# One column in 28 of the second pass's gather fetched row by row from SyncE and ScalarE

**Trace summary.** How to read it: one execution, slowest core, us unless ns; L and a number is a source line. 1 busy time by engine, 2 the same in 40 slices (tenths; PEclk the granted TensorE clock), 3 DMA queues, 4 the chain that set the end, 5 groups by cost and what they waited for, 6 DMA issues and landing times. The chain is left out here.

```text
span 7848.0 us, 64862 instructions
## 1 busy us (share of the span) xinstructions
PE 1239.4 (16%) x5571; PEld 1009.5 (13%) x5571; DVE 3430.9 (44%) x9405; ACT 789.6 (10%) x2379; POOL 5632.1 (72%) x5920
## 2 busy tenths in 40 slices
PE   0000271000000000140000000000033333333336
PEld 0000140000000000130000000000033333333333
DVE  9995696444444444473222222222233333333332
ACT  0000272111111111120000000000000000000001
POOL 6887534777777777636777777777667777777776
PEclk9997696555555555575555555555555555555555
DMA  1002002333333333312222222222122222222221
GB/s 55 14 18 54 19 0 86 129 130 128 129 130 128 130 128 129 111 37 60 53 52 52 52 53 52 52 52 53 24 73 66 66 65 65 65 65 66 66 65 43
DMA packets 369616, 552.97 MB, mean 70 GB/s; under 512 B 119437, under 2 KB 219917, under 8 KB 367952
## 3 DMA queue, kind: packets, MB, share of 16 engines
q1 hardware_dynamic: 198162, 364.93, 12.5%
q0 software_dynamic: 171136, 186.18, 12.1%
q10 hardware_dynamic: 288, 1.57, 0.1%
HBM read 218.74 MB, written 330.35 MB: 70 GB/s over the span
## 5 line engine op out<-in xcount | busy, mean ns | idle before, releaser
L1672 POOL DMA_INDIRECT G<-htab,win x1568 | 1481.5, 945 | 602.1 <-issue 475.7
L1372 POOL DMA_INDIRECT G<-htab,win x1568 | 1515.3, 966 | 530.4 <-issue 330.6
L1772 POOL DMA_INDIRECT G<-htab,win x1568 | 1484.1, 946 | 478.8 <-issue 392.4
L1786 PE MATMUL bank<-We,attr 33*128 33x64 f32 x3136 | 764.4, 422 | 1378.4 <-DMA attr<-attrT 1376.7
L1786 PEld LDWEIGHTS bank<-We,attr 33*128 33x128 f32 x3136 | 696.8, 325 | 1446.0 <-issue 819.9
L1813 DVE TENSOR_TENSOR D<-G,bank 128x256 f32<-128x256 f32 x392 | 165.1, 421 | 1172.6 <-DMA G<-htab,win 1168.2
L1306 PE MATMUL bank<-ident,Wo 128*128 128x128 f32 (+1 forms) x4 | 1.4, 414 | 4082.3 <-PEq L1363 2045.0
L1682 DVE COPY win<-row_src 128x4 int32 (+1 forms) x396 | 68.0, 172 | 1263.5 <-DMA G<-htab,win 1263.5
L1405 DVE SCALAR_TENSOR_TENSOR Wo<-Wo,gate_dst,G 128x128 f32<-128x128 f32 x1568 | 546.1, 348 | 19.2
L1409 DVE SCALAR_TENSOR_TENSOR Wo<-Wo,gate_max,G 128x128 f32<-128x128 f32 x1568 | 540.0, 344 | 0.0
L1693 DVE SCALAR_TENSOR_TENSOR Wo<-Wo,gate_src,G 128x64 f32<-128x64 f32 x1568 | 450.0, 287 | 182.3
(11 more groups left out here) (314 smaller groups left out, 2971.6 us busy)
## 6 DMA issues: line engine op xcount, KB each, us to landing
r<-Wo SPq DMA_DIRECT2D x392, 512.0 KB, 2.8
r<-Wo SPq DMA_DIRECT2D x784, 128.0 KB, 1.8
G<-htab,win POOLq DMA_INDIRECT x4704, 2.5
attr<-attrT SPq DMA_DIRECT2D x392, 64.0 KB, 2.0
htab<-HY SPq DMA_DIRECT2D x6, 1568.0 KB, 5.2
type_sums<-HY SPq DMA_DIRECT2D x1, 6272.0 KB, 18.1
R<-r,win POOLq DMA_INDIRECT x294, 2.5
X<-x SPq DMA_DIRECT2D x1, 3136.0 KB, 19.8
```

The lines of the kernel that those rows point to most:

```text
L1372: pool.indirect_dma_start(G[:, g, k, F:2 * F], None, htab[0], bass.IndirectOffsetOnAxis(win[:, g, k:k + 1], 0)).then_inc(gathered[g], 16)
L1672: pool.indirect_dma_start(G[:, g, k, :], None, htab[1], bass.IndirectOffsetOnAxis(win[:, g, k:k + 1], 0)).then_inc(gathered[g], 16)
L1772: pool.indirect_dma_start(G[:, g, k, :], None, htab[2], bass.IndirectOffsetOnAxis(win[:, g, k:k + 1], 0)).then_inc(gathered[g], 16)
L1786: mm = pe.matmul(bank[b][:, k * F:k * F + F], attr[:, b, k * P:k * P + P], We[:, :], start=True, stop=True)
```

**Timings so far.**

| what | value |
|---|---|
| median of 3 runs | 7850.6 us (7848.95 to 7858.94) |
| the profiled execution, its own time | 7849.78 us |
| span of that execution in the profile | 7848.0 us |
| GpSimd busy, whole span | 5632.1 us (72%) |
| second pass, first to last gather | 3558.9 to 5516.9 us |
| GpSimd busy in that stretch | 1480.54 us |
| VectorE busy in that stretch | 515.56 us |
| ScalarE busy in that stretch | 0.00 us |
| mean busy share of the 16 DMA engines there | 0.21 |

**Task.**

```python
h = jnp.maximum(_layernorm(x, axis=-1), 0.0)
x = x + _L2_gnn_ref(h, edge_index)

def _L2_gnn_ref(x, edge_index):
    dst, src = (edge_index[0], edge_index[1])
    msgs = x[src]
    return jax.ops.segment_sum(msgs, dst, num_segments=x.shape[0])
```

**Patch.** The second pass is cut into 56 segments of 28 columns, seven groups each, with seven groups in flight in place of four. GpSimd gathers 27 columns of a segment. The 128 rows of the last column go to `GR`, which has two buffers, as 128 single transfers of one row (256 bytes): rows 0 to 55 by SyncE, eight behind each store of a group, and rows 56 to 127 by ScalarE, in three batches of 24. At the start the node numbers of these columns are transposed by TensorE, copied by ScalarE and stored to `side_list`; from there the two engines load them into registers, eight or 24 at a time, and address the transfers with them. VectorE reads `GR` in place of `G` for the last column of each segment.

```diff
@@ -39,6 +39,11 @@
 GRP = 4
 PAR = BODY // GRP
 ITERS = TILES // BODY
+SIDE = 28
+SEG = SIDE // GRP
+N_SIDE = TILES // SIDE
+BY_SP = 56
+BY_ACT_Q = P - BY_SP
 KEYS = NT * REL
 KH = KEYS // 2
 LANE = 1 << 11
...
@@ -65,12 +70,12 @@
         eng.wait_ge(s, value)
 
 
-def at(i, g):
-
-    return i + g // PAR, g % PAR
-
-
-def pipeline(eng, *stages):
+def at(i, g, par):
+
+    return i + g // par, g % par
+
+
+def pipeline(eng, *stages, par=PAR, iters=ITERS):
 
 
 
@@ -80,16 +85,16 @@
         if first:
             for g in range(depth):
                 for j in range(g + 1):
-                    stages[j](*at(0, g - j))
-        for g in range(PAR):
+                    stages[j](*at(0, g - j, par))
+        for g in range(par):
             for j, stage in enumerate(stages):
-                if not (last and g + depth - j >= PAR):
-                    stage(*at(i, g + depth - j))
+                if not (last and g + depth - j >= par):
+                    stage(*at(i, g + depth - j, par))
 
     body(0, first=True)
-    with eng.Fori(1, ITERS - 1) as i:
+    with eng.Fori(1, iters - 1) as i:
         body(i)
-    body(ITERS - 1, last=True)
+    body(iters - 1, last=True)
 
 
 def chunks(eng, one):
...
@@ -218,7 +224,8 @@
         ldx, ldi, cst, prep = sem("ldx"), sem("ldi"), sem("cst"), sem("prep")
 
 
-        pool_passed, pe_passed, sp_passed = sem("pool_passed"), sem("pe_passed"), sem("sp_passed")
+        pool_passed, pe_passed, sp_passed, act_passed = (
+            sem("pool_passed"), sem("pe_passed"), sem("sp_passed"), sem("act_passed"))
         weights = ExitStack()
         w_00, w_11, w_20, b_parts = (weights.enter_context(nc.sbuf_tensor(n, [P, 2 * REL * F], BF16))
                                      for n in ("w_00", "w_11", "w_20", "b_parts"))
...
@@ -1651,63 +1658,123 @@
 
         def sum_edges():
 
+
+
             win_ready, gathered, sum_done, sent = (
-                sem("se_win"), sems("se_gathered", PAR), sem("se_sum"), sems("se_sent", 2))
+                sem("se_win"), sems("se_gathered", SEG), sem("se_sum"), sems("se_sent", 2))
+            side_f_done, side_pe, side_i_done, side_kept = (
+                sem("se_side_f"), sem("se_side_pe"), sem("se_side_i"), sem("se_side_kept"))
+            rows_sp, rows_act = sems("se_rows_sp", 2), sems("se_rows_act", 2)
             with ExitStack() as st:
                 def tmp(name, shape, dt=FP32):
                     return st.enter_context(nc.sbuf_tensor(unique(name), shape, dt))
-                win = tmp("win", [P, PAR, GRP], I32)
-                G = tmp("G", [P, PAR, GRP, F])
+                win = tmp("win", [P, SEG, GRP], I32)
+                G = tmp("G", [P, SEG, GRP, F])
+                GR = tmp("GR", [P, 2, F])
                 Wo = tmp("Wo", [P, 2, GRP, F])
+                side_f = tmp("side_f", [P, N_SIDE])
+                side_i = tmp("side_i", [N_SIDE, P], I32)
                 out_v = r2.rearrange("(p t) f -> p t f", p=P)
+                side_v = side_list.rearrange("s p -> (s p)")
+
+                def rows(eng, regs, s, first, b, landed):
+
+                    eng.load(regs, side_v[bass.ds(s * P + first, len(regs))].unsqueeze(0))
+                    for j, reg in enumerate(regs):
+                        p = first + j
+                        node = eng.snap(reg, min_val=0, max_val=NPAD - 1)
+                        eng.dma_start(GR[p:p + 1, b, :], htab[1][bass.ds(node, 1), :]).then_inc(landed, 16)
+
                 with nc.Block() as block:
                     @block.gpsimd
                     def _(pool):
                         def gather(i, g):
-                            n = i * PAR + g
+                            n, r = i * (2 * SEG) + g, g % SEG
                             pool.wait_ge(win_ready, n + 1)
-                            wait(pool, sum_done, (n - PAR) * GRP + GRP + 1)
+                            wait(pool, sum_done, (n - SEG) * GRP + GRP + 1)
                             pool.sem_inc(pool_passed, 1)
-                            for k in range(GRP):
+                            for k in range(GRP - (r == SEG - 1)):
                                 pool.indirect_dma_start(
-                                    G[:, g, k, :], None, htab[1], bass.IndirectOffsetOnAxis(win[:, g, k:k + 1], 0)).then_inc(gathered[g], 16)
-                        pipeline(pool, gather)
+                                    G[:, r, k, :], None, htab[1], bass.IndirectOffsetOnAxis(win[:, r, k:k + 1], 0)
+                                    ).then_inc(gathered[r], 16)
+                        pipeline(pool, gather, par=2 * SEG, iters=N_SIDE // 2)
+
+                    @block.tensor
+                    def _(pe):
+                        pe.wait_ge(side_f_done, 1)
+                        pe.transpose(bank[0][0:N_SIDE, 0:P], side_f[:, :], ident[:, :]).then_inc(side_pe, 1)
+
+                    @block.scalar
+                    def _(act):
+                        act.wait_ge(side_pe, 1)
+                        act.activation(side_i[:, :], bank[0][0:N_SIDE, 0:P], ACT.Copy).then_inc(side_i_done, 1)
+                        act.wait_ge(side_kept, 16)
+                        regs = [act.alloc_register(f"row_act{j}") for j in range(24)]
+
+                        def one(j, b):
+                            s = j * 2 + b
+                            wait(act, sum_done, (s - 1) * SIDE + 1)
+                            act.sem_inc(act_passed, 1)
+                            for first in range(BY_SP, P, len(regs)):
+                                rows(act, regs, s, first, b, rows_act[b])
+
+                        for b in range(2):
+                            one(0, b)
+                        with act.Fori(1, N_SIDE // 2) as j:
+                            for b in range(2):
+                                one(j, b)
 
                     @block.vector
                     def _(dve):
 
                         dve.memset(Wo[:, 1, GRP - 1, :], 0.0).then_inc(sum_done, 1)
-
-                        def sources(n, g):
-                            dve.tensor_copy(win[:, g, :], by_src["row"][:, bass.ds(n * GRP, GRP)]
+                        dve.tensor_copy(side_f[:, :], by_src["row"][:, SIDE - 1:TILES:SIDE]).then_inc(side_f_done, 1)
+
+                        def sources(n, r):
+                            dve.tensor_copy(win[:, r, :], by_src["row"][:, bass.ds(n * GRP, GRP)]
                                             ).then_inc(win_ready, 1)
 
                         def runs(i, g):
-                            n, b = i * PAR + g, g % 2
-                            dve.wait_ge(gathered[g], i * (GRP * 16) + GRP * 16)
-                            wait(dve, sent[b], (i * 2 + g // 2) * 16)
-                            sources(n + PAR, g)
+                            n, b, q, r = i * (2 * SEG) + g, g % 2, g // SEG, g % SEG
+                            of_side = r == SEG - 1
+                            each = (GRP - of_side) * 16
+                            dve.wait_ge(gathered[r], (i * 2 + q) * each + each)
+                            if of_side:
+                                dve.wait_ge(rows_sp[q], i * (BY_SP * 16) + BY_SP * 16)
+                                dve.wait_ge(rows_act[q], i * (BY_ACT_Q * 16) + BY_ACT_Q * 16)
+                            wait(dve, sent[b], (i * SEG + g // 2) * 16)
+                            sources(n + SEG, r)
                             for k in range(GRP):
                                 before = Wo[:, b, k - 1, :] if k else Wo[:, 1 - b, GRP - 1, :]
+                                row = GR[:, q, :] if of_side and k == GRP - 1 else G[:, r, k, :]
                                 dve.wait_ge(sum_done, n * GRP + k + 1)
                                 dve.scalar_tensor_tensor(Wo[:, b, k, :], before,
-                                                         by_src["gate"][:, bass.ds(n * GRP + k, 1)], G[:, g, k, :],
+                                                         by_src["gate"][:, bass.ds(n * GRP + k, 1)], row,
                                                          ALU.mult, ALU.add).then_inc(sum_done, 1)
 
-                        for g in range(PAR):
-                            sources(g, g)
-                        pipeline(dve, runs)
+                        for r in range(SEG):
+                            sources(r, r)
+                        pipeline(dve, runs, par=2 * SEG, iters=N_SIDE // 2)
 
                     @block.sync
                     def _(sp):
+                        regs = [sp.alloc_register(f"row_sp{j}") for j in range(BY_SP // SEG)]
+                        sp.wait_ge(side_i_done, 1)
+                        sp.dma_start(side_list, side_i[:, :]).then_inc(side_kept, 16)
+                        sp.wait_ge(side_kept, 16)
+                        for c in range(SEG):
+                            rows(sp, regs, 0, c * len(regs), 0, rows_sp[0])
+
                         def store(i, g):
-                            n, b = i * PAR + g, g % 2
```

(12 more changed lines are left out.)

**Estimate beforehand.** The prediction took GpSimd's chain of gathers to bound the second pass: 7850.6 us, less 70 for gathers taken off, plus 3 for the list's set-up, about 7784, rounded up to 7788 us for dearer gathers; range 7775 to 8290.

**After the run.** The kernel now needs 8.5% more time.

The kernel takes 8522.1 us with the change (median, 8517.4 to 8525.4) against 7852.3 us before: a ratio of 1.0851, 95% interval 1.0838 to 1.0865. The profiled execution took 8517.44 us, with a span of 8515.7 us. Nearly all of the added time lies in the second pass: from its first to its last gather it lasted 1958.0 us before and lasts 2617.5 us now, 659.5 us more. Divided by its 56 segments of 28 columns that is 46.7 us a segment, against 35.0 us before. (This is the mean of the pass; within SyncE's loop, which holds 52 of the segments, one takes 47.8 us.)

A forecast was written before the change was run, and what follows sets the result against it.

The forecast's parts named there:

- GpSimd's gathers bound the pass: Second pass: GpSimd's chain of gathers, 1.25 us apart, sets the pace; 56 fewer gathers save 70 us.
- SyncE and ScalarE have 33.7 us a segment: Second pass: each engine's new work must fit into the 33.7 us that 27 gathers last, against 35.0 us before.
- A single-row transfer costs 0.40 us of its engine: Second pass: at 0.40 us a transfer, SyncE needs 25 us for 63 and ScalarE 29 us for 72 per segment.
- A register load is one round trip: Second pass: loads fit as one round trip each, seven of 1.2 us on SyncE, three of 1.6 us on ScalarE.
- The double buffer hides the latency of the loads: Second pass: the double buffer was to hide the register loads' latency; no separate time was added for it.
- The way to slower: Second pass: registers load singly, 0.17 us each; ScalarE paces at 41 us a segment, about 8190 us; chance of slower 0.44.
- Transfers issued on both queues together cost ScalarE more: ScalarE's issues: two transfers issued together on both queues cost 1.75 against 1.14 us, pushing towards slower.

**Why the prediction was wrong.**

The kernel became 8.5% slower (8522 against 7852 us; 95% interval of the ratio 1.0838 to 1.0865). The main cause: SyncE needs 46.7 us of its own instructions for each segment of 28 columns (one of the pass's 56 parts, with seven stores and 56 single-row transfers by SyncE), and 2.4 of every 6.55 us of them go to register loads that stop it from issuing. GpSimd could do the segment's 27 gathers in 33.7 us, but it must wait for VectorE, which waits for SyncE's stores (1941.3 us), and SyncE itself waits for nobody. With the loads inside the pass taken out on both engines and every single-row transfer left in (with old row numbers), the kernel took 7779.1 us, 0.9% faster than before the change.

The prediction point by point:

- *GpSimd's gathers bound the pass, and taking 56 of them saves 56 x 1.25 = 70 us.* Right, as long as nobody else is slower: without the loads the gathers came 1.25 us apart again and the kernel was 71.8 us faster than before (7779.1 against 7850.9 us).
- *SyncE and ScalarE have 33.7 us a segment.* Right, and it was the test to make. With one column in 56 taken from GpSimd, the same work had 68.7 us to fit in, and the kernel took 7814.5 us, 36 us less than before, where 28 x 1.25 = 35 us were to be had.
- *A single-row transfer costs 0.40 us of its engine.* Nearly right: 0.42 us on SyncE and 0.38 us on ScalarE. But SyncE's share was put at 25 us a segment with each store counted as one more such transfer; where the loads were gone and nothing was waited for, a store with its eight rows took 4.10 us, 28.7 us a segment. That left 5 us for the loads, not 8.6.
- *A register load is one round trip that fits into 1.2 us on SyncE and 1.6 us on ScalarE.* This is the step that failed. No row of the profile before had such a load, and the prediction filled the hole with what would just fit. A load at an address that the loop computes is two loads, first the list's address, then the numbers: 1.05 + 1.08 us for eight registers on SyncE, 1.14 + 2.83 us for 24 on ScalarE, about 2.4 and 4.1 us with the address arithmetic. Seven times 2.4 us and 29 us of rows and stores are 46 us on SyncE; three times 4.1 us and some 28 us of rows, with half a loop's turn, are near 42 us on ScalarE. Neither fits into 33.7 us.
- *The double buffer hides the latency of the loads.* It hides the time until rows are there, not the time in which an engine that waits for its registers issues nothing; here that time was the cost.
- *The way to slower: registers come in one by one, at half an issue (0.17 us) each, and ScalarE becomes the pace with 41 us a segment, 8190 us.* The way was the right one, its parts were not. A load does get longer with each register: four take 0.66 us and eight 1.08 us on SyncE, 24 take 2.83 us on ScalarE, which is 0.11 us for each and 0.2 us besides. The address load on top was not thought of. And SyncE, not ScalarE, was the slower: with ScalarE's loads alone taken out the time stayed (8526.7 us), with SyncE's alone it fell to 8263.8 us, and only there ScalarE paced, at 41.6 us. That this is near the 41 us that the prediction had named is luck: 0.17 us a register was too much, and the missing address load made up for it (12.2 us forecast for the three loads, 3 x 4.1 us measured). With SyncE's loads priced too low, the range, up to 8290 us, ended below the result.
- *Transfers issued on both queues together cost ScalarE more.* Not here: its issues stayed at 0.21 us beside SyncE's 0.23 us.

How much of a load is the address: with the lists read from an address known in advance the address loads vanished and the kernel took 8066.5 us, 456 us less than the 8522.1 us with the change; that is half of SyncE's load time, and the other half with the rows still kept it above GpSimd.

The Trainium skill (Runtime: NRT & Kernel Launch, section "Instruction fetch mechanics") puts a register load at about 200 ns per register. The runs here have 0.11 us for each further register of one load, and the measurement decides.

What stays open: at each turn of SyncE's loop, once in two segments, it did nothing for about 2.5 us (2.4 to 2.8), near 1.3 us a segment. The traces show it, but no run isolated it. It starts at the branch that closes the loop. In each of these 25 holes of the kernel after, one 8 KB packet of the DMA queue that the profile calls `instruction` starts; in the kernel before a turn leaves SyncE idle for 0.12 us, and from 3700 to 5500 us that queue has no packet. The Trainium skill says in the same section of Runtime: NRT & Kernel Launch that a taken branch whose target is outside the window held for the engine forces a fetch before it can go on. The traces agree with that in these packets; that the packet is what SyncE waits for is not shown.

Open too is what an address load consists of: at 1.05 us it takes longer than a load of four numbers (0.66 us), so the number of registers alone doesn't set its price.

**What to carry to other kernels.**

Before work moves to an engine that looks idle, add up all of its instructions for one period, the loads of registers and their addresses too, and hold the sum against the period of the engine that is to be relieved; an operation that no row prices is best measured alone before it is budgeted. Follow the waits from engine to engine to the one that waits for nobody; it can be the one that paces, however low its busy time, as issues and register loads are not in it. An empty view of waits is a hint and no proof: ScalarE's was empty too, and with ScalarE's loads taken out the time stayed (8526.7 us). If the new work doesn't fit, moving less of it may: half of the columns here gave half of the hoped gain of 70 us, while all of them cost 670 us.

**What the runs showed of the hardware that was not expected.**

- A register load in a loop at a computed address in device memory brought a second load with it, of the address: 1.05 us on SyncE, 1.14 us on ScalarE. At an address known when the kernel is built there was none.
- The load's time grew with the number of registers: 0.66 us for four and 1.08 us for eight on SyncE, 2.83 us for 24 on ScalarE.
- A transfer of one row of 256 bytes took 0.21 to 0.23 us to issue, less than the 0.33 us (before) to 0.38 us (after) of a 128 KB store, and 7168 of them left the duration of the gathers as it was (944 and 947 ns).
- In the pass that issues the single rows, each turn of SyncE's loop left it idle for 2.4 to 2.8 us, with a packet of the `instruction` queue in each; in the kernel before it was 0.12 us, without such packets.
